# Expert weights in whole 128-row loads, and x3 of the shared network loaded two half groups ahead

### Which function is being tuned?

```python
def _L0_ffn_ref(x, Wr, W1, b1, W2, b2, sW1, sb1, sW2, sb2):   # D=192, E=8, K=2, H=768
    xf = x.reshape(-1, Dx)                                     # 4096 x 192, "x3" in the kernel
    logits = xf @ Wr.T
    topv, idx = jax.lax.top_k(logits, K)
    gate_k = jax.nn.softmax(topv, axis=-1)
    gates = jnp.zeros((T, logits.shape[-1]), x.dtype).at[jnp.arange(T)[:, None], idx].add(gate_k)
    h = jax.nn.relu(jnp.einsum('td,ehd->teh', xf, W1) + b1)
    y = jnp.einsum('teh,edh->ted', h, W2) + b2
    moe = jnp.einsum('te,ted->td', gates, y)
    sh = jax.nn.relu(xf @ sW1.T + sb1) @ sW2.T + sb2
    out = moe + 0.1 * K * sh
```

### Which lines change?

The third part of an expert's w1 is loaded with all 128 rows of the array in memory (before: 97). `x3_in` becomes two tiles, the second in space that holds a raw part of the shared weights earlier and the last expert's w2 later. `load_x3(0)` and `load_x3(1)` are issued at the start, and `load_x3(h + 2)` where `load_x3(h + 1)` stood. The w2 of the last expert is loaded after the split of the 15th half group. The ones and zeros of the bias rows are set in the new tile.

```diff
--- before.py
+++ after.py
@@ -251,7 +251,9 @@
     ws1 = Packed(after_conv, "ws1", HID)
     xs_t = Packed(after_conv, "xs_t", HT)
     y_slot_at = after_conv.at
-    x3_in = after_conv("x3_in", [P, 2, HT])
+    x3_in_1 = after_conv("x3_in_1", [P, 2, HT])
+    x3_in_0 = w2_flat[:, NT * ROW + 3 * HID:NT * ROW + 3 * HID + 2 * HT].rearrange("p (j t) -> p j t", t=HT)
+    x3_in = (x3_in_0, x3_in_1)
     out_rows = after_conv("out_rows", [P, 2, HS, EMB])
     y_slot = Floor(nc, y_slot_at)("y_slot", [P, 2, 2, EMB])
     assert after_conv.at <= qkv_at
@@ -356,7 +358,7 @@
     logits_read, coef2_step = sem("logits_read"), sem("coef2_step")
     dve_passed, pe_passed = sem("dve_passed"), sem("pe_passed")
     h2_kept, x3_kept, x3_t_kept = sem("h2_kept"), sem("x3_kept"), sem("x3_t_kept")
-    x3t_in, b2_in, w2_in, h2_loaded = sem("x3t_in"), sem("b2_in"), sem("w2_in"), [sem("h2_loaded0"), sem("h2_loaded1")]
+    x3t_in, b2_in, w2_in, h2_loaded = [sem("x3t_in0"), sem("x3t_in1")], sem("b2_in"), sem("w2_in"), [sem("h2_loaded0"), sem("h2_loaded1")]
     shared_hi, shared_lo, one_rows_copied, bias_scaled = sem("shared_hi"), sem("shared_lo"), sem("one_rows_copied"), sem("bias_scaled")
     x_hi, x_lo, hs_done, hs_hi_ready, hs_lo_ready = sem("x_hi"), sem("x_lo"), sem("hs_done"), sem("hs_hi_ready"), sem("hs_lo_ready")
     ys_done, h2_plus, shared_ready, out_stored = sem("ys_done"), sem("h2_plus"), sem("shared_ready"), sem("out_stored")
@@ -501,7 +503,7 @@
             sp.wait_ge(x3_t_kept, 32 * g + 32)
             t = slice(HT * half, HT * half + HT)
             for j, n in ((0, P), (1, TAIL)):
-                sp.dma_start(x3_in[0:n, j, :], d["x3t"][g, 0:n, j, t]).then_inc(x3t_in, 16)
+                sp.dma_start(x3_in[half][0:n, j, :], d["x3t"][g, 0:n, j, t]).then_inc(x3t_in[half], 16)
 
         def load_h2(h):
             g, half = h // 2, h % 2
@@ -520,8 +522,8 @@
                 sp.wait_ge(w1_hi, 3 * EARLIER_RAW[e] + 3)
                 sp.wait_ge(w1_lo, 2 * EARLIER_RAW[e] + 2)
             raw = w1_raw[RAW_OF[e]]
-            for i, n in ((0, P), (1, P), (2, REST)):
-                sp.dma_start(raw[i][0:n], d["w1"][e, 0:n, i, :]).then_inc(w1_in[RAW_OF[e]], 16)
+            for i in range(3):
+                sp.dma_start(raw[i], d["w1"][e, :, i, :]).then_inc(w1_in[RAW_OF[e]], 16)
 
         def load(s, par):
             row = sp.value_load(slot_row[0:1, bass.ds(s, 1)], min_val=0, max_val=NE * REGION)
@@ -533,6 +535,7 @@
         store_h2(G - 3)
         sp.wait_ge(chunk_done, KP * G)
         load_x3(0)
+        load_x3(1)
         load_h2(0)
         sp.wait_ge(v_done, 2 * G)
         sp.dma_start(bs2[:], d["bs2"].broadcast_to([P, EMB])).then_inc(bs2_in, 16)
@@ -542,10 +545,10 @@
         sp.wait_ge(shared_lo, 3)
         sp.dma_start(b2[:].rearrange("p e n -> p (e n)"), d["b2"].broadcast_to([P, NE * EMB])).then_inc(b2_in, 16)
         for h in range(HALVES):
-            if h + 1 < HALVES:
+            if h + 2 < HALVES:
                 sp.wait_ge(x_hi, 3 * h + 3)
                 sp.wait_ge(x_lo, 2 * h + 2)
-                load_x3(h + 1)
+                load_x3(h + 2)
             if h == 0:
                 sp.wait_ge(proj_done, SUB * G)
                 load_w1(0)
@@ -669,8 +672,8 @@
         steady(pool, front, both)
 
         pool.wait_ge(chunk_done, KP * G)
-        for n, (tile, value) in enumerate(((ones[:], 1.0), (x3_in[TAIL:REST, 1, :], 0.0), (x3_in[TAIL:TAIL + 1, 1, :], 1.0),
-                                           (x3_in[REST - 1:REST, 1, :], 1.0))):
+        for n, (tile, value) in enumerate(((ones[:], 1.0), (x3_in_0[TAIL:REST, 1, :], 0.0), (x3_in_0[TAIL:TAIL + 1, 1, :], 1.0),
+                                           (x3_in_0[REST - 1:REST, 1, :], 1.0))):
             pool.memset(tile, value).then_inc(ones_ready, 1)
             pool.wait_ge(ones_ready, n + 1)
         both(G - 1)
@@ -705,7 +708,9 @@
         all_sent(2, 1)
         pool.wait_ge(w1_hi, 3 * 6)
         pool.wait_ge(w1_lo, 2 * 6)
-        load_w2(range(4, NE))
+        load_w2(range(4, NE - 1))
+        pool.wait_ge(x_lo, 2 * (HALVES - 1))
+        load_w2(range(NE - 1, NE))
         def take_meta(s, par, half):
 
             pool.wait_ge(x_slot_in[par], 16 * (half + 1))
@@ -938,14 +943,14 @@
 
         def one_rows():
             act.wait_ge(ones_ready, 4)
-            act.activation(xs_t.rest[TAIL:REST], x3_in[TAIL:REST, 1, :], ACT.Copy).then_inc(one_rows_copied, 1)
+            act.activation(xs_t.rest[TAIL:REST], x3_in_0[TAIL:REST, 1, :], ACT.Copy).then_inc(one_rows_copied, 1)
 
         def x_hi_out(h):
-            act.wait_ge(x3t_in, 32 * (h + 1))
+            act.wait_ge(x3t_in[h % 2], 32 * (h // 2 + 1))
             least(act, hs_done, HP * h)
-            act.activation(xs_t.hi[:], x3_in[:, 0, :], ACT.Copy).then_inc(x_hi, 1)
+            act.activation(xs_t.hi[:], x3_in[h % 2][:, 0, :], ACT.Copy).then_inc(x_hi, 1)
             for part in (xs_t.both[0:TAIL], xs_t.rest[0:TAIL]):
-                act.activation(part, x3_in[0:TAIL, 1, :], ACT.Copy).then_inc(x_hi, 1)
+                act.activation(part, x3_in[h % 2][0:TAIL, 1, :], ACT.Copy).then_inc(x_hi, 1)
 
         def hs_hi_out(h, pairs=range(HP)):
             least(act, ys_done, HS * h)
@@ -1939,8 +1944,8 @@
         def x_lo_out(h):
             dve.wait_ge(x_hi, 3 * h + 3)
             least(dve, hs_done, HP * h)
-            dve.tensor_tensor(xs_t.lo[:], x3_in[:, 0, :], xs_t.hi[:].bitcast(F32), ALU.subtract).then_inc(x_lo, 1)
-            dve.tensor_tensor(xs_t.both[TAIL:P], x3_in[0:TAIL, 1, :], xs_t.both[0:TAIL].bitcast(F32), ALU.subtract).then_inc(x_lo, 1)
+            dve.tensor_tensor(xs_t.lo[:], x3_in[h % 2][:, 0, :], xs_t.hi[:].bitcast(F32), ALU.subtract).then_inc(x_lo, 1)
+            dve.tensor_tensor(xs_t.both[TAIL:P], x3_in[h % 2][0:TAIL, 1, :], xs_t.both[0:TAIL].bitcast(F32), ALU.subtract).then_inc(x_lo, 1)
 
         def hs_lo_out(h, pairs=range(HP)):
             least(dve, ys_done, HS * h)
```

### What did one profiled run look like?

How to read it: one execution, slowest core, us unless ns; L and a number is a source line. 1 busy time by engine, 2 the same in 40 slices (tenths; PEclk the granted TensorE clock), 3 DMA queues, 4 the chain that set the end, 5 groups by cost and what they waited for, 6 DMA issues and landing times.

```text
span 1045.0 us, 19606 instructions
## 1 busy us (share of the span) xinstructions
PE 906.0 (87%) x5994; PEld 836.5 (80%) x5995; DVE 589.1 (56%) x1200; ACT 477.1 (46%) x950; POOL 321.2 (31%) x416
## 2 busy tenths in 40 slices
PE   5888989999999999886798555578999999999993
PEld 3667878887887878785698555578999999999993
DVE  3777676776868686783755432454444444444431
ACT  4454453646455454541333322234555555555551
POOL 3012131303021121310517760000454444454443
PEclk9999999999999999998698867889999999999997
DMA  8410060605032184222326455321333333333332
GB/s 275 130 61 1 2 228 0 227 0 197 30 125 102 40 322 154 87 78 74 96 63 203 156 175 188 109 89 31 47 50 49 53 49 47 51 50 49 49 53 23
DMA packets 57302, 99.60 MB, mean 95 GB/s; under 512 B 10425, under 2 KB 45850, under 8 KB 55330
## 3 DMA queue, kind: packets, MB, share of 16 engines
q1 hardware_dynamic: 40018, 78.03, 22.8%
q0 software_dynamic: 15456, 18.75, 10.0%
q10 hardware_dynamic: 1792, 2.36, 0.7%
HBM read 72.51 MB, written 49.09 MB: 116 GB/s over the span
## 4 chain that ended last, share of the span: by engine, by line
PE 46%; issue 13%; DVE 13%; DMA 13%; POOL 5%; SPq 4%; ACT 4%; POOLq 0%; DVEq 0%; ACTq 0%
PE psum L136 17%; PE psum L1128 13%; PE psum L1576 12%; DMA x_in<-x3t 10%; DMA out<-y_slot,tokens 2%; SPq L504 2%; DVE row_max L1656 2%; DVE rope L1716 1%; PE psum L1419 1%; POOL out L729 1%; SPq L458 1%; DVE u_t L1711 1%; DVE probs L1659 1%; ACT x L833 1%; DVE att L1678 1%
## 5 line engine op out<-in xcount | busy, mean ns | idle before, releaser
L1576 PE MATMUL psum<-w_sb,h_t 128*128 x936 | 158.6, 326 | 0.0
L136 PE MATMUL psum<-xs_t_hi,ws_hi 128*128 128x256 f32 x330 | 105.1, 318 | 55.7 <-ACT xs_t_rest L948 34.6
L729 POOL DMA_INDIRECT out<-y_slot,tokens x78 | 125.4, 1607 | 89.4 <-ACT y_slot L1096 55.8
L1576 PEld LDWEIGHTS psum<-w_sb,h_t 128*128 128x128 f32 x936 | 151.2, 190 | 0.3 <-issue 0.3
L136 PEld LDWEIGHTS psum<-xs_t_hi,ws_hi 128*128 128x128 f32 x330 | 67.4, 204 | 58.0 <-ACT xs_t_rest L948 47.5
L136 PE MATMUL psum<-xs_t_rest,ws_rest 97*128 97x256 f32 x330 | 97.5, 295 | 0.0
L136 PE MATMUL psum<-xs_t_lo,ws_hi 128*128 128x256 f32 x330 | 97.4, 295 | 0.0
L136 PE MATMUL psum<-xs_t_hi,ws_lo 128*128 128x256 f32 x330 | 97.0, 294 | 0.0
L136 PE MATMUL psum<-xs_t_both,ws_both 128*128 128x256 f32 x330 | 97.0, 294 | 0.0
L608 POOL TENSOR_TENSOR coef<-coef,minus_half 128x4 f32<-128x4 f32 x8 | 8.2, 1021 | 246.5 <-DVE coef L1694 246.5
L2134 DVE TENSOR_SCALAR h_t<-psum 128x512 f32<-128x512 f32 x39 | 27.0, 692 | 80.5 <-PE psum L136 80.5
(11 more groups left out here) (271 smaller groups left out, 2456.7 us busy)
## 6 DMA issues: line engine op xcount, KB each, us to landing
slot_rows<-pad_rows SPq DMA_DIRECT2D x8, 3104.0 KB, 14.4
w_sb<-patches SPq DMA_DIRECT2D x7, 1536.0 KB, 6.6
x_slot<-slot_rows SPq DMA_DIRECT2D x40, 194.0 KB, 2.5
w_sb<-w POOLq DMA_DIRECT2D x8, 576.0 KB, 7.5
w_raw<-w SPq DMA_DIRECT2D x10, 384.0 KB
out_rows<-h_of_groups SPq DMA_DIRECT2D x16, 192.0 KB, 3.3
out<-out_rows SPq DMA_DIRECT2D x16, 192.0 KB
h_of_groups<-h SPq DMA_DIRECT2D x6, 384.0 KB, 2.5
```

Source lines behind the costliest of these rows:

```text
L136: m = pe.matmul(out, stationary[i], moving[i], start=(i == 0), stop=(i == 4))
L729: pool.indirect_dma_start(out=d["out"], out_offset=bass.IndirectOffsetOnAxis(ap=tokens[:, j:j + 1], axis=0), in_=y_slot[:, j, 1, :], in_of ...
L1576: m = pe.matmul(psum[:, j, 0:EMB], h_t[par][:, c, P * j:P * j + P], w2[:, bass.ds(e, 1), c, :].rearrange("p a n -> p (a n)"), start=(c == ...
```

### How fast was the old version?

| | |
|---|---|
| median of 3 | 1046.8 us (1045.37 to 1052.93) |
| the profiled execution | 1046.79 us, span 1045.0 us |
| PE, busy share of the span | 87% |
| DVE / ACT / POOL | 56% / 46% / 31% |
| chain that ended last: PE / issue / DVE / DMA | 46% / 13% / 13% / 13% |
| of it, by line: DMA `x_in<-x3t` | 10% |
| DMA over the span | mean 95 GB/s |

### What was expected?

The prediction took the arrival of x3 as the bound: 75 us of waits removed, less 12 us returned by DMA traffic, is 63 us net, 1046.8 to 984 us, range 968 to 1004.

### What happened to the run time?

Run time went down by 6.8%.

The kernel after takes 976.98 us (973.69 to 977.89, four runs) against 1046.74 us before. The ratio is 0.932, with a 95% interval of 0.927 to 0.936: about 70 us less.

What follows compares the result with a forecast made beforehand.

Steps and rivals of the forecast that it cites:

- What bound the stage: Half groups where ACT splits x3: seven waits for x3, 75.1 us in all; 7.9 us each without, about 20 with.
- an uneven load: SyncE queue: w1's 97-row part is spread unevenly over the DMA engines and holds up x3 behind it, 16.95 us to land.
- two mends instead of one: Expert loads: whole 128-row parts and x3 issued one half group earlier mend both uneven load and queue order; 75.1 us.
- what DMA traffic gives back: Half groups with weights: about 1.73 MB, 7.6 us at 233 GB/s against 7.9; about 2 us added to each of six, 12 us.
- The way to no gain: w1 queue: 97-row part no slower than its bytes, queue rate limits; about 1038 or 1050 us; same 0.03, slower 0.01.
- Off the path, as forecast: GpSimd's scatters and the last expert's delayed w2 still end before the expert slots, about 30 us after the last delayed x3.

### Why was the prediction right: one uneven load held the queue?

**What bound the stage.** The prediction said that the shared network's half groups waited for x3, 75.1 us in seven waits, and would take 7.9 us each without them. After the change no such wait is left, and of the four steps that had the longest waits two take 7.9 and 8.0 us; the first takes 11.8 us, as told below, and the second 8.7 us. From the first split of x3 to the last the stage lost 71.8 us, and the kernel 69.8 us (1046.74 to 976.98).

**Which part did it.** The main cause is the 97-row load of each expert's third part. With 128 rows alone, everything else as before, the kernel took 980.25 us against 1049.69 us for the kernel before, run beside it; with the 97 rows cut into 96 and 1, the same bytes in the same order, 979.65 us. With 127 rows it took 1077.71 us in a single execution. Before the change, the trace shows the DMA engines 0.06 busy at 25 GB/s over 7 us in which all compute engines stood still: one engine of sixteen carries the whole part, 298 kB, which by an estimate at that rate takes 11.9 us. That is less than the about 20 us between two splits, but the engine has more to carry: in those 7 us the packets came one at a time, and 21 of the 64, about half of the bytes, were GpSimd's. What stands behind the part on the SyncE queue waits: x3 landed 18.8 us after its issue in that wait, and after the change 3.7 us in the median. The prediction had read an uneven load from x3's 16.95 us to land beside the DMA engines' mean share of 0.56, a mean that leaves room for other readings; the narrow window shows one engine, and the runs with 97 rows cut or filled up show which load it was.

The Trainium skill, DMA: Bandwidth & Descriptors, section "Why a DMA increments its semaphore by 16 and not by 1", says that a load is spread over the largest number of engines, up to 16, that divides the size of its slowest dimension, and gives 96 and 128 partitions as 16 engines and 127 as one. By that rule 97 rows go to one. The runs agree: with 96 and 1 rows the kernel gains 70 us, and with 127 rows it waits 102.1 us for x3 where it waited 75.1 us with 97.

**The step that missed: two mends instead of one.** The prediction said that the change mends both the uneven load and the order of the queue. Loading x3 two half groups ahead alone gave 1031.64 us, a ratio of 0.983, 18 us less than before, and turned 75.1 us of waiting for x3 into 71.1 us of waiting for w1. On top of the 128-row load nothing is resolved: 0.932 (0.927 to 0.936) with both, 0.934 (0.931 to 0.936) with 128 rows alone. With the rows mended, x3 was waited for 0.9 us in all where it was still loaded one half group ahead, so there was almost nothing left for the second tile to take.

**The term that was mis-sized: what DMA traffic gives back.** The prediction took 233 GB/s, from the 6.6 us between issue and landing of a patches' load, as the rate for everything, and added 2 us to each of six half groups, 12 us. (With both amounts in the same KB its 7.6 us for a half group are 7.4.) Such a rate is no ceiling: at its densest, over 16 us, the stage ran at 297 GB/s with a DMA share of 0.90, and neither x3 nor w1 was waited for. That term was zero. Time was given back elsewhere, and less. The step from the eighth half group's split to the ninth's took 19.1 us before with 12.6 us of waiting for x3, so 6.5 us without it, but took 11.8 us after. VectorE is busy 11.05 of 11.9 us there, as the row of the kernel after shows (columns: stretch, length, PE, PEld, DVE, ACT and POOL busy, granted clock, DMA share, GB/s):

```profile
565.40:577.30 11.90, 10.11 (x70) 9.79 (x70) 11.05 (x37) 5.17 (x12) 9.16 (x10) 0.86 0.67 225
```

Part of its routing work (`running`, `place`, `rows_f`) had been hidden in the wait, and now stands in the chain: 5.4 us. With that in place of the 12 us the sum is 75.1 - 5.4 = 69.7 us, which happens to be the 69.8 us measured; the start of the stage lay 3.9 us later in this profile and other steps moved by a microsecond either way, so the match is closer than the account.

**The way to no gain.** The prediction named one: the 97-row part is no slower than its bytes, the queue's rate is the limit for any row count, and the time is 1038 or 1050 us, two figures given without a working. With 97 rows kept and x3 loaded two half groups ahead the rate was indeed the limit, at 1031.64 us, but the row count set it: with 128 rows the same queue kept pace.

**Off the path, as forecast.** The last expert's w2, now held back until x3's second tile is free, was issued at 627.9 us. The eight loads of w2 landed 5.3 to 8.7 us after their issue, and PE first multiplied with w2 at about 658 us, so it was not waited for.

### What carries over to other kernels?

Count the rows of every load: a load of 97 or of 127 rows, as a matrix with a bias row can have, held up what stood behind it here, and filling it up to 128 rows, or cutting the odd row off, brought 69 to 70 us. When a small DMA lands late, look at a narrow window inside the wait before reordering: a DMA share of one sixteenth pointed to the uneven load here, where the mean of 0.56 over the whole step hid it. Prefetching further ahead does little against a queue that can't keep the pace: it brought 18 us here, and most of the wait moved to the next thing from that queue.

### What did the runs show of the hardware that I had not expected?

More bytes were quicker by far: 128 rows (393 kB) instead of 97 (298 kB, the page's 291.0 KB of 1024 bytes) took the kernel from 1049.69 to 980.25 us, and one row less than 128 put it at 1077.71 us. DMA traffic that averaged 149 to 189 GB/s in the four steps with waits from 579 to 663 us ran at 297 GB/s over 16 us after, beside GpSimd's scattered rows. The granted TensorE clock was 1.00 (2.4 GHz) in these 16 us, where the four steps before had means of 0.66 to 0.82 with PE idle about half the time.

The uneven load also held up the issuing of DMAs: one of x3's took SyncE 11.8 us before, with a median of 0.48, and none took over 0.9 us after.
